# A recurrence of 512 steps in an engine loop: a body of 8 steps in place of 16

### Which function is being tuned?

```python
def step(h, inp):
    xz_t, xr_t, xc_t = inp
    z = sigmoid(xz_t + h @ Wwz.T + bwz)
    r = sigmoid(xr_t + h @ Wwr.T + bwr)
    c = tanh(xc_t + h * r @ Ww.T + bw)
    h_new = z * h + (1.0 - z) * c
    return (h_new, h_new)

h  = expert_layer(x, emb_table, gate_table, expert_w, expert_b)   # B, S, D = 32, 512, 128
h  = h + attention(layernorm(h), attention_weights)
xl = layernorm(h)                     # xz, xr, xc = xl @ Wuz.T + buz, ...
_, hs = scan(step, zeros(32, 256), (xz, xr, xc))
out = h + sigmoid(hs @ Wo.T + bo)
```

### What was edited?

PACK goes from 2 to 1. A pass of the loop holds one body, 8 steps, instead of two, and the loop runs 63 times instead of 31 after the pass that is written out ahead of it. The last argument of `body` is true for the first 8 steps alone, as before: with one body to a pass, the test names `n == 0` in full.

```diff
-PACK = 2
+PACK = 1
@@ scan_schedule
             def pack(n):
                 for i in range(PACK):
                     body(rows(eng, n, BODY * PACK, BODY * i), rows(eng, n, 2 * PACK, 2 * i),
-                         rows(eng, n, 16 * PACK, 16 * i), isinstance(n, int) and i == 0)
+                         rows(eng, n, 16 * PACK, 16 * i), isinstance(n, int) and n == 0 and i == 0)
 
             pack(0)
             with eng.Fori(1, S // BODY // PACK) as n:
                 pack(n)
```

### Where does the old version spend its time?

One profiled execution on the slowest core, in us unless ns is written; L12 is line 12 of the kernel. 1 busy time (PEld: TensorE's weight loads), 2 busy tenths in 40 slices (PEclk: granted clock), 3 DMA queues, 4 the chain that ended last, 5 costly groups with the idle time before them and its releaser, 6 DMA issues.

```text
span 2031.4 us, 102253 instructions
## 1 busy us (share of the span) xinstructions
PE 1856.9 (91%) x38986; PEld 1663.6 (82%) x38986; DVE 1637.8 (81%) x9579; ACT 738.8 (36%) x3618; POOL 870.8 (43%) x2278
## 2 busy tenths in 40 slices
PE   4999999998898999999999999899999999999988
PEld 3787888886797888888888888788888888888888
DVE  5877777776797888888888888878888888888887
ACT  1545454545233333333333333333333333333333
POOL 5666666661243333333333333333333333333333
PEclk8999999999999999999999999999999999999999
DMA  2111111110000000000000000000000000000000
GB/s 59 33 40 34 39 34 40 32 41 18 16 17 14 14 14 17 14 14 17 14 14 16 15 14 17 14 14 14 15 16 14 16 15 14 16 15 14 16 15 14
DMA packets 56238, 41.55 MB, mean 20 GB/s; under 512 B 3732, under 2 KB 53426, under 8 KB 55864
## 3 DMA queue, kind: packets, MB, share of 16 engines
q1 hardware_dynamic: 51768, 27.11, 4.6%
q0 software_dynamic: 4096, 8.46, 2.0%
HBM read 18.78 MB, written 16.78 MB: 18 GB/s over the span
## 4 chain that ended last, share of the span: by engine, by line
PE 61%; issue 9%; DVE 6%; ACT 1%; POOL 1%; DMA 0%; POOLq 0%; DVEq 0%
PE bank L744 61%; DVE u_b L651 3%; DVE u L648 2%; DVE u_a L647 2%; ACT c L453 1%; POOL rstd L349 0%; DMA emb<-table,ids_now 0%; POOL emb L311 0%; DVE xf L583 0%; PE bank L669 0%; ACT scan_x L406 0%; POOLq L55 0%; POOLq L179 0%; POOL scales L369 0%; POOL gwork L334 0%
## 5 line engine op out<-in xcount | busy, mean ns | idle before, releaser
L446 ACT ACTIVATE r<-bank 128x32 f32<-128x32 f32 x1024 | 153.0, 198 | 690.3 <-PE bank L744 690.3
L744 PE MATMUL bank<-scan_x,w_x 128*128 (+1 forms) x1548 | 372.9, 324 | 1.1 <-ACT scan_x L406 1.1
L381 POOL TENSOR_TENSOR rh<-r,h 128x32 f32<-128x32 f32 x512 | 134.4, 262 | 536.1 <-ACT r L446 536.1
L383 POOL TENSOR_TENSOR zh<-z,h 128x64 f32<-128x64 f32 x512 | 195.8, 383 | 369.4 <-ACT z L450 369.4
L744 PE MATMUL bank<-u_a,w_h 128*128 128x32 f16 x4096 | 211.4, 179 | 112.0 <-issue 111.7
L629 DVE TENSOR_TENSOR rh_a<-r,h 128x32 f16<-128x32 f32 x1024 | 181.5, 219 | 127.6 <-ACT r L446 120.8
L744 PEld LDWEIGHTS bank<-u_a,w_h 128*128 128x128 f16 x4096 | 167.2, 97 | 117.5 <-issue 114.6
L744 PEld LDWEIGHTS bank<-scan_x,w_x 128*128 128x128 f32 x1548 | 239.3, 195 | 1.8 <-ACT scan_x L406 1.5
L648 DVE TENSOR_TENSOR u<-c,omz 128x32 f32<-128x32 f32 x1024 | 240.0, 234 | 0.1
L744 PE MATMUL bank<-u_b,w_h 128*128 128x32 f16 x4096 | 207.9, 179 | 10.9
L448 ACT ACTIVATE one_less_z<-bank 128x64 f32<-128x64 f32 x512 | 115.0, 225 | 278.5 <-PE bank L744 278.5
(11 more groups left out here) (112 smaller groups left out, 4427.3 us busy)
## 6 DMA issues: line engine op xcount, KB each, us to landing
residual_scratch<-h SPq DMA_DIRECT2D x32, 256.0 KB, 2.4
res<-residual_scratch SPq DMA_DIRECT2D x128, 64.0 KB
out<-fin SPq DMA_DIRECT2D x128, 64.0 KB
emb<-table,ids_now POOLq DMA_INDIRECT x128, 2.8
w_h_in<-whT SPq DMA_DIRECT2D x1, 768.0 KB, 5.5
w_x<-wxT SPq DMA_DIRECT2D x1, 384.0 KB, 3.9
w_expert_in<-expert_wT SPq DMA_DIRECT2D x1, 320.0 KB, 3.0
const<-consts SPq DMA_DIRECT2D x1, 131.5 KB, 2.5
```

What stands on the lines that cost most here:

```text
L381: nc.gpsimd.tensor_tensor(rh[:, 0], r[:, 0], old[:, 0], ALU.mult).then_inc(g["rh"][0], 1)
L383: nc.gpsimd.tensor_tensor(zh[:], z[:], old, ALU.mult).then_inc(g["zh"], 1)
L446: nc.scalar.activation(r[:, m], pre_r[q][m][:, k:k + B], ACT.Sigmoid).then_inc(g["r"][m], 1)
L744: return mm(dst, w, x, start=first, stop=last, skip_group_check=True)
```

### What were the times without the change?

| what | value |
|---|---|
| median of three runs | 2028.84 us (2028.24 to 2030.72) |
| the profiled execution: its span | 2031.4 us |
| TensorE busy | 1856.9 us, 91% |
| VectorE busy | 1637.8 us, 81% |
| ScalarE busy | 738.8 us, 36% |
| GpSimd busy | 870.8 us, 43% |
| mean granted clock of TensorE | 0.950 of full speed |
| instructions executed | 102,253 |
| queue that fetches instructions (q8) | 356 packets, 5.83 MB |
| chain that ended last | TensorE 61%, issue 9%, VectorE 6% |

### What did the forecast say?

The prediction took TensorE to bound the recurrence, with its jumps back exposed on the path that sets the end: 32 more jumps x 4.50 us = 144 us on 2028.84 us gave 2173 us; predicted 2172 us, range 2150 to 2186 us.

### Did it help?

New time over old: 0.9429, so faster.

| | before | after |
|---|---|---|
| median of four runs each | 2029.27 us | 1913.52 us (1913.21 to 1914.04) |
| the profiled execution: its span | 2031.4 us | 1911.4 us |
| TensorE's waits on issue in the recurrence | 111.7 us in 30 | 9.9 us in 62 |
| TensorE busy | 1856.9 us | 1837.8 us |
| mean granted clock of TensorE | 0.950 | 0.994 |

The kernel is faster by 115.75 us: a ratio of 0.9429, 95% interval 0.9415 to 0.9442. It jumps back twice as often, and yet the waits at the jump have gone almost to nothing.

What follows compares the result with a forecast made beforehand.

Steps and rivals of the forecast that it cites:

- the stall should not depend on the length of the body: At TensorE's jump back: an 8-step body stalls like a 16-step one, so 32 more jumps cost 144 us.
- a body half as long would be too: Loop's instruction fetch: 5.83 MB for 102,253 executed looks fetched anew every pass; the 8-step body would also be.
- The rival that was named: Loop's jump back: the halved body stays on the core and the jump needs no fetch; 1894 us, chance 3%.
- the 30 stalls of before go too: Part of that rival, at TensorE's jumps: 30 x 4.50 = 135 us saved, for 1894 us.
- The price of a jump: TensorE's jump back in the recurrence: 47.22 us a pass less 42.72 us for 16 steps, 4.50 us each.
- The split into wait and clock: Behind TensorE's jump: of 4.50 us, 3.7 us is bare wait on issue, the rest work slowed by a 0.59 clock.
- The other engines' jumps hide under this one: In the loop: other engines need TensorE's next r product, so their jumps hide under TensorE's; no time was added.
- TensorE sets the pace: In the recurrence: TensorE sets the pace, groups of four steps 10.68 us apart, 16 steps about 42.7 us.

Runs made afterwards that it cites:

- a pass of 1,722 instructions: Changed kernel (8 steps to a pass) with 36 unread products more in each step of TensorE, 830 products a pass; 2191.24 us in one run.
- the two passes of 1,793 and 1,946 instructions: 1,793: kernel before, 16 steps, without zh_b and h_b products, 2022.58 us; 1,946: changed kernel, 8 steps, padded by 50 products a step, 2640.86 us.
- 4,577 instructions: TensorE's pass with PACK = 4, a body of 32 steps on all engines, in place of the change's PACK = 1; 1957.41 us in one run.

### Why was the prediction wrong, and where it was right?

**The main cause.** The prediction said 2172 us and slower; the kernel took 1913.52 us in place of 2029.27 us. TensorE's instructions for 16 steps, 2,289 by the trace, don't stay on the core, so every jump back waited for its target to be fetched, 3.7 us on average, and the granted clock was 0.50 and 0.59 in the next 4.2 us behind the two jumps that were read. Those for 8 steps, 1,146, stay, so the jump needs no fetch and waits 0.16 us. With TensorE's pass alone made short the kernel took 1909.08 us against 2027.11 us, and with TensorE's alone kept long 2036.52 us. The packets that fetch instructions went from 356 to 17 in the first and stayed at 356 in the second.

**The step that failed** is "the stall should not depend on the length of the body". It rested on 5.83 MB fetched for 102,253 executed instructions, about 57 bytes each, read as a loop that is fetched anew in every pass. That was right of the 16-step loop. It was carried over to the 8-step loop without evidence ("a body half as long would be too"), and the traffic of one size can't say on which side of a limit another size lies. After the change 0.28 MB was fetched for 102,749 instructions, under 3 bytes each. It is the size of the pass that counts: with 16 steps and 30 jumps kept, but TensorE's pass cut to 1,265 instructions by leaving out half of its recurrent products, there were 18 packets and hardly a wait; with the 8-step pass padded to 1,946 instructions, 581 packets, stalls of 3.0 to 3.6 us, and 2640.86 us.

**The rival that was named** is what happened: that the halved body stays and "the 30 stalls of before go too", for 1894 us. It was given 3%, far too little for a branch on which the sign hangs. Its size was good. What it left out is that 62 jumps without a fetch still cost 0.26 us each, 16 us, and 1894 + 16 = 1910 us.

**The price of a jump held.** It was read as 4.50 us, from a pass of 47.22 us against 42.72 us for 16 undisturbed steps. With 32 steps to a pass, which leaves 14 jumps, the sum by this price was 14 x 4.5 = 63 us above some 1897 us without stalls, 1960 us, and the time 1957.41 us. The split into wait and clock held too: the waits of TensorE fell by 101.8 us and its busy time by 19.1 us, together 120.9 us, against the 120.0 us between the profiled spans.

**"The other engines' jumps hide under this one"** held as far as it mattered: with their passes left long and TensorE's made short, none of the gain was lost. Set in the middle of TensorE's pass they cost some 0.22 us each.

**"TensorE sets the pace"** was wrong as a matter of throughput, though the sum did not need it. With a quarter of its recurrent products left out, groups of four steps stayed 10.67 us apart, where they had been 10.68 us. So a step is not set by the sum of TensorE's products: TensorE has slack, and 36 more products a step, 0.94 us of work, cost 0.54 us. That a step is set by the chain of its results from engine to engine fits this, and also that the stall was exposed all the same, as TensorE would be a link of that chain; no run measured the chain by itself.

**The fetch at a taken branch.** The Trainium skill (Runtime: NRT & Kernel Launch, Instruction fetch mechanics) says that a taken branch whose target is not in the current window of two pages of instructions (256 each) waits for a DMA fetch of it. The traces agree that such a fetch stalls, 3.7 us a jump and 11 packets a pass before, but not with a window of two pages for TensorE: a pass of 1,722 instructions jumped back without a fetch. The same section gives TensorE room for 2048 instructions. By that figure the two passes of 1,793 and 1,946 instructions would have stayed; both stalled, and the measurement decides.

**What stays open** is why a pass of 1,722 instructions stayed and one of 1,793 did not. The packets give a hint: passes of 2,289 and 4,577 instructions fetched 11 and 19 packets each, so a packet is some 286 instructions, an estimate; by it the pass of 1,793 fills 6.3 packets, and 9 were fetched. Some of the room may thus go to instructions beyond the pass. How the pass lies in blocks may count as well, and no run moved it without changing its size.

### What carries over to other kernels?

At a loop's jump back, look at the wait on "issue" of the engine with the most instructions and at the packets of the instruction queue. If passes and packets go together, the pass doesn't stay on the core: either cut that engine's pass until the packets vanish, or, if that can't be done, make passes longer so that there are fewer jumps. Each engine has its own loop and can have its own length: here TensorE alone had to be short. Where a cost may vanish below a size, the traffic at one size tells nothing of the other side, and a forecast should give that branch real weight.

### What did the runs show of the hardware?

- For TensorE a pass of 1,722 instructions was not fetched again in 62 jumps, and one of 1,793 was, in 30. A jump back with a fetch waited 3.3 to 3.7 us on average whether the pass held 1,946, 2,289 or 4,577 instructions; one without waited 0.16 us after the change.
- A pass of 32 steps, in which another engine's instructions were fetched again as well (124 packets on its queue in place of 18), took 1957.41 us, which TensorE's 14 stalls alone account for.
- A stall of 4.17 us cost more than itself: the granted clock was 0.50 in the 4.2 us behind it, where after the change it stayed at 1.00.
- With the recurrent products halved, TensorE's granted clock stood at 0.51, near the lower level of 1.2 GHz, from 600 to 1900 us, with TensorE busy for 1279 of 1300 us by the profile. The kernel with half the recurrent products took 1947.96 us, longer than the one with all of them and no stalls, 1913.52 us.
